# Register reads moved ahead of their batch, and a filter loop whose vector operands move to PSUM and to ScalarE

**Trace summary.** One profiled execution on the slowest core, in us unless ns is written; L12 is line 12 of the kernel. 1 busy time (PEld: TensorE's weight loads), 2 busy tenths in 40 slices (PEclk: granted clock), 3 DMA queues, 4 the chain that ended last, 5 costly groups with the idle time before them and its releaser, 6 DMA issues. The chain is left out here.

```text
span 5194.5 us, 86274 instructions
## 1 busy us (share of the span) xinstructions
PE 3675.7 (71%) x13832; PEld 2593.6 (50%) x13833; DVE 3420.4 (66%) x9751; ACT 1930.0 (37%) x5438; POOL 3302.8 (64%) x3432
## 2 busy tenths in 40 slices
PE   7777777777798666666666588788878655555555
PEld 4455555555564555555555355555555444444444
DVE  6588888888843477777777467777777644444444
ACT  1366666666553511111111266666666300000000
POOL 0277777777300277777777576666666477777776
PEclk9877777777898777777777676766676677777777
DMA  3244444444210244444444233333333233333333
GB/s 95 65 128 126 126 126 126 126 126 126 82 32 0 82 121 115 111 112 114 112 111 114 68 107 104 102 101 102 100 102 102 69 108 111 112 111 112 111 112 100
DMA packets 345758, 533.31 MB, mean 103 GB/s; under 512 B 84200, under 2 KB 237899, under 8 KB 345675
## 3 DMA queue, kind: packets, MB, share of 16 engines
q0 software_dynamic: 146432, 386.15, 26.8%
q1 hardware_dynamic: 192187, 139.83, 9.4%
q10 hardware_dynamic: 7056, 6.48, 0.4%
HBM read 502.55 MB, written 29.61 MB: 102 GB/s over the span
## 5 line engine op out<-in xcount | busy, mean ns | idle before, releaser
L708 POOL DMA_INDIRECT e_rows<-table,e_stage x3328 | 3263.5, 981 | 1547.8 <-issue 1357.6
L753 PE MATMUL banks<-e_rows,e_hot 128*128 128x273 f32 (+2 forms) x4992 | 1693.4, 479 | 738.9 <-DMA e_rows<-table,e_stage 449.1
L760 DVE TENSOR_TENSOR acc<-acc,banks 128x273 f32 (+3 forms) x3328 | 1297.1, 390 | 772.1 <-PE banks L753 583.2
L753 PEld LDWEIGHTS banks<-e_rows,e_hot 128*128 128x128 f32 x4992 | 1112.3, 257 | 1010.7 <-issue 503.2
L753 PE MATMUL banks<-e_rows,e_weighted_hot 128*128 128x257 f32 x1664 | 684.4, 548 | 21.4 <-ACT e_weighted_hot L911 18.3
L875 ACT ACTIVATE e_apart<-const,dst_loc 128x128 bf16<-128x128 f32 x1664 | 507.2, 389 | 0.1
L719 ACT COPY e_stage<-src_idx 128x8 int32 (+1 forms) x416 | 79.5, 194 | 1009.1 <-DMA e_rows<-table,e_stage 986.9
L753 PEld LDWEIGHTS banks<-e_rows,e_weighted_hot 128*128 128x128 f32 x1664 | 387.7, 261 | 120.9 <-issue 31.5
L1566 DVE TENSOR_TENSOR e_rows<-e_rows,banks 128x384 f32<-128x384 f32 (+1 forms) x416 | 154.1, 411 | 170.8 <-DMA e_rows<-table,e_stage 145.0
L911 ACT ACTIVATE e_weighted_hot<-e_hot,e_weight 128x128 f32<-128x128 f32 x832 | 254.4, 388 | 16.4 <-ACT e_weight L906 14.7
L1198 DVE TENSOR_TENSOR e_rows<-e_rows,banks 128x1024 f32<-128x1024 f32 x208 | 252.4, 1214 | 0.0
(11 more groups left out here) (295 smaller groups left out, 5194.3 us busy)
## 6 DMA issues: line engine op xcount, KB each, us to landing
e_edge_in<-in_edge_attr SPq DMA_DIRECT2D x832, 80.0 KB
e_rows<-table,e_stage POOLq DMA_INDIRECT x3328, 2.7
e_node_rows<-node_line SPq DMA_DIRECT2D x104, 256.0 KB, 3.3
table<-n_row SPq DMA_DIRECT2D x49, 132.0 KB, 1.7
table<-fn_row ACTq DMA_DIRECT2D x49, 129.0 KB, 2.5
X<-in_x SPq DMA_DIRECT2D x1, 6272.0 KB, 22.8
values<-table SPq DMA_DIRECT2D x49, 128.0 KB, 2.0
table<-gn_row SPq DMA_DIRECT2D x49, 128.0 KB
```

Source lines behind the costliest of these rows:

```text
L708: nc.gpsimd.indirect_dma_start(out=rows[:, u, q, 0:width], out_offset=None, in_=table, in_offset=bass.IndirectOffsetOnAxis(ap=stage[:, u, ...
L753: nc.tensor.matmul(banks[:, 2 + q % 4, 0:width], onehot, rows, start=True, stop=True).then_inc(summed_tile, 1)
L760: nc.vector.tensor_tensor(at, at, banks[:, 2 + q % 4, 0:width], ALU.add).then_inc(added, 1)
```

**Timings so far.**

| | us |
|---|---|
| median of 3 runs | 5203.55 (5202.39 to 5203.79) |
| the profiled execution's own time | 5196.4 |
| its span, first to last instruction | 5194.5 |
| PE / DVE / ACT / POOL busy | 3675.7 / 3420.4 / 1930.0 / 3302.8 |
| mean granted TensorE clock | 0.76 of full |

**Reference program.**

```
L0: alpha = leaky(s[src] + s[dst]); a = softmax over dst (8 heads); agg = segment_sum(V[src] * a, dst)
L1: W = (rbf @ W_r2m.T + b) * C(dist);                  agg = segment_sum(h[src] * W, dst)     (width 128)
L2: a = softmax over dst (1 head, with edge_attr @ We); agg = segment_sum(h[src] * a, dst)
L3: agg = segment_sum(xw[src] * norm, dst)
```

**Patch.**

1. Block numbers and node-block numbers of a batch stand in one row of 12 words (`batch_row`), in SBUF. `RowAhead` reads the row of batch j+1 in the middle of batch j: in e0 (8 words) and e2 (12 words) behind the add of step 6 and, in e0, behind the second `weigh`; in e1 and e3 (12 words) behind `one_hot`. At turn 0 the registers are copied from kept ones, as the read came in the loop's iteration before. The separate reads of node-block numbers on DVE inside the loops go. PE, ACT and SP keep theirs.
2. In e1 `columns` (the column numbers) and `we_attn` are copied once to PSUM bank 5, and the DVE operations L1549 and L1573 read them there.
3. To free that bank, e1's sums turn over three banks (2, 3, 4) and not four: the sum of step q waits for the add of the step that last used its bank.
4. In e1 `scale_radial` is ACT's: one copy and eight activations of 128x32 with a per-partition scale, at the head of ACT's batch, behind `stage_indices`.
5. The set-up fills `batch_row` (a memset and four small operations).

```diff
-        step_block = sb(top, "step_block", [1, STEPS], I32)
-        step_tile = sb(top, "step_tile", [1, STEPS], I32)
+        lines = sb(top, "lines", [P, BATCHES * ROW_REGS], I32)
+        batch_row = lines[0:1, :].rearrange("p (n c) -> p n c", c=ROW_REGS)
+        step_tile = lines[TILE_LINE:TILE_LINE + 1, 0:BATCHES * G]
...
+        class RowAhead:
+            def __init__(self, tag, count):
+                self.count = count
+                self.kept = [nc.vector.alloc_register(f"{tag}_ahead{q}") for q in range(count)]
+                self.loaded = None
+                self.read_kept(0)
+            def read_kept(self, n):
+                nc.vector.load(self.kept, batch_row[0:1, bass.ds(n, 1), 0:self.count].squeeze(1))
+            def of_turn(self, r):
+                if r == 0:
+                    return [nc.vector.snap(c, min_val=0, max_val=NB - 1) for c in self.kept]
+                return self.loaded
+            def read(self, n, r):
+                if not inside(n):
+                    return
+                if r == RING - 1:
+                    self.read_kept(n)
+                else:
+                    self.loaded = nc.values_load_multi_w_load_instructions(
+                        batch_row[0:1, bass.ds(n, 1), 0:self.count].squeeze(1), engines=[DVE_ENGINE], ...)[1]
...
-        def sum_tile(pe, j, q, onehot, rows, summed_tile, added, width):
-            pe.wait_ge(added, j * G + q + 1)
-            nc.tensor.matmul(banks[:, 2 + q % 4, 0:width], onehot, rows, start=True, stop=True).then_inc(summed_tile, 1)
+        def sum_tile(pe, j, q, onehot, rows, summed_tile, added, width, turn=4):
+            pe.wait_ge(added, j * G + bank_free(q, turn))
+            nc.tensor.matmul(banks[:, 2 + q % turn, 0:width], onehot, rows, start=True, stop=True).then_inc(summed_tile, 1)
+        def bank_free(q, turn):
+            before = q - turn if q >= turn else max(e for e in range(G) if e % turn == q) - G
+            return before + 5
...
# softmax_edges, DVE batch (e0, e2)
-                            blocks = load_blocks(DVE_ENGINE, j)
+                            blocks = ahead.of_turn(r)
-                            if k is not None:
-                                b = load_ranked(DVE_ENGINE, k)
-                            if last is not None and not even:
-                                b_last = load_ranked(DVE_ENGINE, last)
+                            if not many:
+                                b, b_last = blocks[G], blocks[G + 1]
...
                             if many and more:
                                 weigh(j + 1, un, 1)
+                            ahead.read(j + 1, r)
                             if k is not None and not even:
                                 node.dve_refine(dve, k, 1)
                             add(7)
...
# plain_edges (e1, e3)
+                sum_banks = 3 if filtered else 4
+                columns = banks[:, 5, 0:P] if filtered else banks[:, 6, 0:P]
+                we_attn = banks[:, 5, P:P + EDGE_DIM]
...
+                        def scale_radial(n, u, w):                       # on ACT
+                            act.wait_ge(edge_ready[u], arrived(n, u))
+                            if later(n, 1):
+                                act.wait_ge(turned, n - 1)
+                            act.sem_inc(carriers, 1)
+                            nc.scalar.copy(scaled[:, w, :, RADIAL:].squeeze(2), cutoff[:, bass.ds(n * G, G)])
+                            for q in range(G):
+                                last = nc.scalar.activation(scaled[:, w, q, 0:RADIAL], edge_in[:, u, q, EDGE_DIM:], ACT.Copy, scale=cutoff[:, bass.ds(n * G + q, 1)])
+                            last.then_inc(scaled_ready, 1)
...
                             if inside(j + RING):
                                 stage_indices(act, j + RING, r, stage, staged, gathered)
+                            if filtered and inside(j + 2):
+                                scale_radial(j + 2, (r + 2) % RING, r % 2)
...
-                        def scale_radial(n, u, w):                       # on DVE
-                            ...
-                            v.tensor_copy(scaled[:, w, :, RADIAL:], by)
-                            v.tensor_tensor(scaled[:, w, :, 0:RADIAL], edge_in[:, u, :, EDGE_DIM:], by.broadcast_to([P, G, RADIAL]), ALU.mult).then_inc(scaled_ready, 1)
...
                             if inside(j + 1):
                                 one_hot(j + 1, un)
+                            ahead.read(j + 1, u)
                             add(2)
```

More of the change, by code:

```diff
@@ L727, in load_blocks, with end @@
             return nc.values_load_multi_w_load_instructions(
-                step_block[0:1, bass.ds(n * G, G)], engines=[engine], min_val=0, max_val=NB - 1,
+                batch_row[0:1, bass.ds(n, 1), 0:G].squeeze(1), engines=[engine], min_val=0, max_val=NB - 1,
                 skip_runtime_bounds_check_because="clamped when they were made")[1]
+        class RowAhead:
[17 more added lines that the diff above has]
+                    self.loaded = nc.values_load_multi_w_load_instructions(
+                        batch_row[0:1, bass.ds(n, 1), 0:self.count].squeeze(1), engines=[DVE_ENGINE], min_val=0, max_val=NB - 1,
+                        skip_runtime_bounds_check_because="clamped when they were made")[1]
+            def end(self):
+                for c in self.kept:
+                    nc.vector.free_register(c)
         def load_ranked(engine, k):
@@ L759, in add_tile @@
             at = acc[:, bass.ds(block, 1), 0:width].squeeze(1)
-            nc.vector.tensor_tensor(at, at, banks[:, 2 + q % 4, 0:width], ALU.add).then_inc(added, 1)
+            nc.vector.tensor_tensor(at, at, banks[:, 2 + q % turn, 0:width], ALU.add).then_inc(added, 1)
         def softmax_edges(tag, table, row_w, sum_w, heads, node_work=None):
@@ L1305, in batch @@
                                 tile_maxima(j + 2, r % 2)
+                        ahead = RowAhead(tag, G if many else ROW_REGS)
                         if many:
@@ L1311, in _ @@
                             node_turns(nc, DVE_ENGINE, batch)
+                        ahead.end()
+                        if not many:
                             for k in range(IN_LOOP - 1, NB):
@@ L1402, in _ @@
                         if filtered:
+                            scale_radial(0, 0, 0)
+                            scale_radial(1, 1, 1)
                             keep_scaledT(0, 0)
@@ L1530, in _ @@
                         dve.sem_inc(added, 4)
-                        columns = iota_n if filtered else banks[:, 6, 0:P]
-                        if not filtered:
-                            v.tensor_copy(columns, iota_n).then_inc(columns_ready, 1)
-                            dve.wait_ge(columns_ready, 1)
+                        v.tensor_copy(columns, iota_n).then_inc(columns_ready, 1)
+                        dve.wait_ge(columns_ready, 1)
                         if filtered:
                             dve.sem_inc(logits, RING)
-                            dve.sem_inc(scaled_ready, RING)
                             for k in range(2):
@@ L1572, in logit_products @@
                             dve.wait_ge(logits, n + RING)
[L1573 removed]
+                            v.tensor_tensor(logit_part[:, :, :], edge_in[:, u, :, 0:EDGE_DIM], we_attn.unsqueeze(1).broadcast_to([P, G, EDGE_DIM]), ALU.mult).then_inc(products, 1)
                         def edge_logits(n):
@@ L1582, in _ @@
                             for n in range(2):
-                                scale_radial(n, n, n)
                                 logit_products(n, n)
@@ L1590, in batch @@
                             un, u2 = (u + 1) % RING, (u + 2) % RING
-                            blocks = load_blocks(DVE_ENGINE, j)
+                            blocks = ahead.of_turn(u)
                             first, second = k is not None and u % 2 == 0, k is not None and u % 2 == 1
-                            if k is not None and (second or not filtered):
-                                b = load_ranked(DVE_ENGINE, k)
+                            b = blocks[G]
                             def add(q):
-                                add_tile(dve, j, q, blocks[q], summed_tile, added, width)
+                                add_tile(dve, j, q, blocks[q], summed_tile, added, width, sum_banks)
                             if filtered and inside(j + 2):
@@ L1625, in batch @@
                             add(4)
-                            if filtered and inside(j + 2):
-                                scale_radial(j + 2, u2, u % 2)
                             add(5)
@@ L1632, in batch @@
                             add(7)
+                        ahead = RowAhead(tag, ROW_REGS)
                         node_turns(nc, DVE_ENGINE, batch)
+                        ahead.end()
                         if filtered:
```

30 lines of the change are left out of this document (18 added, 12 removed).

**Effect.** The kernel now needs 3.6% less time.

The changed kernel takes 5015.86 us (median of 4 runs, 5011.07 to 5020.09) against 5202.97 for the kernel before on the same chip: a ratio of 0.964 (0.9623 to 0.9657), 3.6% faster. The forecast was 4977 with a range of 4938 to 5045. The profiled execution took 5011.07, so that between profiled executions 185.3 us are gained where the sum had 226.

The account below looks back on a forecast made before the run. The prediction took the gathers on POOL as every loop's floor, 8 x 1.251 = 10.0 us a batch. Its terms: 5196.4 - 100 - 62 - 66 + 2 = 4970, with 7.1 for the median 4977; range 4938 to 5045.

Parts of the forecast that it names:

- The floor of 10.0 us a batch: Every loop: eight gathers of 1.251 us that can't overlap on POOL; the loops exceed this by 268 us in all.
- e1: Loop whose gathers take 1141.1 us, 100.4 over the floor, through long gathers; 1040 to 1045 us foreseen.
- e3: Loop whose gathers take 1040.7 us, at the floor already, with DVE idling; gain 0, 1041 us foreseen.
- The operands in PSUM: e1: with the second input of L1549 and L1573 in PSUM, long gathers become short; 100 us, bounds 0 and 100.4.
- Three banks: e1: DVE may wait 1.3 us a batch for filters, inside its 1.6 under the floor; cost 0, at most 135 us.
- DVE's wait for the gather: e1: a sign of the forecast, this wait was to be above 1.4 us a batch.
- ACT's scaling: e1: nine small operations on ACT, 2.1 us a batch, covered by its wait of 3.77 for PE; cost 0.
- e0: Loop where the read ahead hides under the second L1198; 0.70 us a batch or 73 us, taken as 62, bounds 0 and 75.8.
- the term of e2: Loop e2: head loses 1.19 us a batch, the read is exposed by 0.53; taken as 66 us, bounds 34 and 91.8.
- rival D: Whole kernel: reads exposed, no release, e2's 34 us lost to longer waits for PE; 5204 us, 2 in 100.
- A: DVE's sequencer stands still for each read wherever put; e0 gives 0, e2 34, e1 100; 5072 us, 10 in 100.
- B: e1 doesn't get its 100: gathers stay long, or PE or ACT takes the wait's place; 5078 us, 6 in 100.

Follow-up runs that it names:

- weights_sbuf: Changed kernel with we_attn back in SBUF, so the product over the logit weights has two SBUF inputs again; 5079.99 us, ratio 0.9776.
- columns_sbuf: Changed kernel with e1's column numbers back in SBUF, the weights staying in PSUM; 5046.92 us, ratio 0.9711.
- banks_only: Kernel before with e1's sums over three banks alone, operands in SBUF and scaling on DVE; 5199.42 us, ratio 1.0.
- reads_only: Kernel before with the register read ahead alone; e1 keeps SBUF operands, four banks and scaling on DVE; 5124.74 us, ratio 0.9857.
- dve_scale: Changed kernel with the scaling of the radial features back on DVE; 5026.73 us, ratio 0.9659.
- spread_first: As split_by_four, but in e2 PE does the matmul that the running maximum waits for behind its first sum; 4942.66 us, ratio 0.9507.
- split_read: Changed kernel with e2's read made four reads of 3, 3, 2 and 2 words, each behind a scan; 5050.96 us, ratio 0.9714.
- split_by_four: Changed kernel with e2's 12 words in three reads of 4, each behind a scan; 4961.02 us, ratio 0.9541.

**Why the prediction was right or wrong.**

**Right.** The floor of 10.0 us a batch: e1 and e3 came to 1038.8 and 1039.4, and e2 could be brought to 1042.2. The operands in PSUM: 102.3 against 100, with POOL's busy time at 785 and no gather over 1.2 us; weights_sbuf and columns_sbuf take it back operand by operand. The pair of one operation with and without PSUM, in e1 and e3 of the kernel before, was enough to tell this. The two runs give 61.4 and 26.7 us, 88 of the 102 by which POOL's busy time fell; the rest is no further cause, since the gathers that start under the three operations account for all of it in the kernel before (51.6, 47.0 and 3.5). Three banks: no cost by banks_only, neither in time nor in the adds' wait for PE. DVE's wait for the gather was to be above 1.4 us a batch and is 1.16, so the cover was thinner than I had it. In part that is because the head wait that the read ahead removes comes back as 25 us of waiting for PE's sums (reads_only), a term that the prediction put at nothing. ACT's scaling: a copy of 0.20 us and eight activations of 0.31 at a pitch of 0.225, 1.9 us a batch for an estimate of 2.1; in the records PE waits for them once, 4.7 us. No run shows a gain of it beyond the noise; the trace puts it at 1.6 us (dve_scale) to 3.5 (L1558 in the kernel before).

**e0: right, with two errors in it that cancel.** The head's idle time fell by 72.4, for 73 forecast, and the stage by 55.3 for 62. But what remains there, 22.7 us, is not 0.2 in each of 104 heads. Most of it stands in one turn of four: in turn 0, after the loop's branch and with the copies that I had put at "some 0.1", the timeline shows 0.75:

```profile
1004.22 0.17 DVE L1184 TENSOR_TENSOR e_tops<-const,e_maxes 64x14 f32<-64x14 f32 x1
1005.14 0.43 DVE L1253 TENSOR_TENSOR acc<-acc,e_scale_to 128x256 f32 x1 [0.75 <-issue]
```

On average it is 0.73 in turn 0 and 0.11 in the other turns. The kernel before had 1.23 and 0.83, so 0.40 of the difference of 0.62 was there already, with the branch, and the copies' share can't be over some 0.2. The stage is still 20 us above the floor. These 26 turns would explain that in size (26 x 0.75 = 20), but no run took them away, so it is argued and not shown.

**Wrong: the term of e2, 66 taken and 24.5 measured** (1062 to 1070 us foreseen for its gathers, 1108.0 measured). The total of 5015.86, 39 above the forecast, still lies in the range because that left room for e0 and e2 to give half. Longer waits for PE in e2 stand in the prediction only in rival D, so that this step was wrong and the range covered it by its width. Its parts, one by one. The head was to lose 1.19 us a batch, 124 in all, and lost 123.5. The read was to be exposed by 0.65 in odd turns, 34, and is by 39.0; by 0.4 in even turns, 21, and is by 23.1. These three hold within 7 us; the odd turns cost more than I had since the read takes 1.02 us there and not 0.86. What is missing in the sum is a fourth part: DVE's wait for PE's L1049 at the running maximum, which grew by 27 us. My account of it: the 1.19 us at the head had given PE time to bring its first sums, the node block's product and this matmul ahead of DVE; with the head gone, DVE was there before. I had asked of each removed stall what it frees, and in e2 not what is late next. spread_first shows this wait to be worth 16 us of the stage when the reads are out of the way. With it and the 7 of larger exposure the term of e2 is 66 - 27 - 7 = 32. The other 7 or 8 us are small things that the windows show: the head gives 118.0 inside the stage and not 124, since some batches' heads lie outside it, and DVE's other waits and its busy time grow by 2.9 and 3.8; against that stand the 3 us that I had taken off. They are also of the size by which e2 differs between executions of one code.

The length of the read was off as well, and there the way of reasoning failed, though the number (0.86 as the upper value) did not. I drew a line through 1 word and 8 words. The reads go by fours: 4 words 0.344, 8 words 0.598, 12 words 0.850, while 2, 3 and 10 cost 0.53, 0.75 and 1.07. The line gave 0.76 for twelve, and it misled me in split_read, where it gives 0.39 for 3 words.

Of the rivals, A (a read costs its length wherever it is put) is refuted in its reason by e0, where the instruction behind the read has no idle time with 1.21 us of DVE work given ahead; in e2 more than half of each read is exposed, as that rival says. B and C fall by e1 at 1038.8. D falls by the result.

**What to carry to other kernels.**

When a gather on GpSimd's queue sets the pace and its duration varies, look at what DVE runs beside it: one of two operands moved from SBUF to PSUM costs DVE nothing and gave 100 us here. A register read is hidden by what the engine was given before it, or by a wait that it would have had anyway, so place it behind the longest operation that is dispatched ahead, and cut it to the sizes that are cheap. And for each stall that is removed ask whose lateness it had covered: in e2 the other engine's queue order had to follow before the gain arrived.

**What was not expected of the hardware.**

- The time of a register read by DVE's sequencer goes by whole groups of four words: 1 word 0.309 us, 2 0.53, 3 0.75, 4 0.344, 8 0.598, 10 1.07, 12 0.850. These are the usual times. Reads of 12 words in odd turns of e2 take up to 1.23; and in e3 of the kernel before, 46 of 95 reads of 8 words take 0.92 to 1.72, each while SP reads registers too, and the 49 others 0.59 to 0.61.
- The read doesn't wait for DVE to run empty: in e0 one of 0.598 us costs nothing behind an operation of 1.21.
- A gather that starts during a DVE operation with two SBUF operands ends 0.81 to 0.83 us after that operation, wherever in it the gather starts: those that start 0.32, 0.22 and 0.19 us into it take 1.72, 1.81 and 1.85. That holds for all 607 gathers in the e1 of before, reads_only, weights_sbuf and columns_sbuf that start between 0.04 us after its start and 0.13 before its end. Who is first counts: in 11 cases the gather starts in the operation's first 0.03 us, takes its 0.94, and it is the DVE operation that is longer, 1.26 to 1.29 us where 1.22 is usual. By one operand each, the product over the logit weights costs POOL 61.4 / 104 = 0.59 us a batch and the compare 26.7 / 104 = 0.26.
- The granted TensorE clock rose where a stage became shorter: e0 from 0.76 to 0.80, e1 from 0.75 to 0.83, e2 from 0.70 to 0.71, then 0.76 in split_by_four and 0.79 in spread_first. All of these are means between its two levels. Which is cause and which effect was not tried; part of the last steps in e2 may be the clock's.
